# A state-space mixer: heads in pairs, zero rows in short products, first-half terms made head by head

**Trace summary.** How to read it: one execution, slowest core, us unless ns; L and a number is a source line. 1 busy time by engine, 2 the same in 40 slices (tenths; PEclk the granted TensorE clock), 3 DMA queues, 4 the chain that set the end, 5 groups by cost and what they waited for, 6 DMA issues and landing times. The chain is left out here.

```text
span 1192.0 us, 20582 instructions
## 1 busy us (share of the span) xinstructions
PE 1057.0 (89%) x7476; PEld 941.4 (79%) x7476; DVE 914.1 (77%) x2217; ACT 581.7 (49%) x1333; POOL 423.2 (35%) x306
## 2 busy tenths in 40 slices
PE   5699999999999999999999999999999665696840
PEld 4689989898989899989898999998989555564630
DVE  6897979797979697979797978888787758494530
ACT  5645545454546464545454545455554224373520
POOL 2332333333333333332414141414151510578864
PEclk9899999999999999999999999999999885697775
DMA  8000101011111111111101020202010041689874
GB/s 267 3 35 18 54 19 55 18 54 36 37 36 37 36 37 37 37 37 36 54 19 56 17 70 3 71 1 72 1 55 1 36 102 37 178 192 199 167 101 64
DMA packets 47060, 71.04 MB, mean 60 GB/s; under 512 B 12026, under 2 KB 18938, under 8 KB 46946
## 3 DMA queue, kind: packets, MB, share of 16 engines
q1 hardware_dynamic: 37650, 48.24, 12.6%
q0 software_dynamic: 9312, 21.52, 9.8%
HBM read 42.28 MB, written 28.51 MB: 59 GB/s over the span
## 5 line engine op out<-in xcount | busy, mean ns | idle before, releaser
L401 PE MATMUL bank<-uL,WH 128*128 128x256 f32 x1088 | 323.8, 298 | 10.0 <-ACT XC L735 9.7
L401 PE MATMUL bank<-uH,WH 128*128 128x256 f32 x1088 | 307.6, 283 | 0.0
L401 PE MATMUL bank<-uH,WL 128*128 128x256 f32 x1088 | 307.6, 283 | 0.0
L401 PEld LDWEIGHTS bank<-uL,WH 128*128 128x128 f32 x1088 | 206.7, 190 | 26.6 <-ACT XC L735 11.4
L401 PEld LDWEIGHTS bank<-uH,WL 128*128 128x128 f32 x1088 | 206.9, 190 | 1.4
L401 PEld LDWEIGHTS bank<-uH,WH 128*128 128x128 f32 x1088 | 206.7, 190 | 0.0
L1044 DVE SCALAR_TENSOR_TENSOR XC<-RAW,CW,XC 128x256 f32<-128x256 f32 x384 | 181.4, 539 | 0.0
L727 ACT COPY RAW<-bank 128x256 f32<-128x256 f32 x144 | 54.0, 375 | 169.0 <-DVE XC L1044 73.5
L751 ACT ACTIVATE SZ<-bank 128x256 f32<-128x256 f32 x128 | 48.4, 378 | 172.3 <-PE bank L401 167.9
L373 POOL TENSOR_TENSOR XC<-XC 128x512 f32<-128x512 f32 x48 | 62.3, 1297 | 154.6 <-ACT XC L787 152.3
L348 POOL TENSOR_TENSOR AH<-A1H,TAB 128x1024 fp32r<-128x1024 f32 x31 | 59.1, 1906 | 157.7 <-PE bank L521 145.1
(11 more groups left out here) (229 smaller groups left out, 2310.7 us busy)
## 6 DMA issues: line engine op xcount, KB each, us to landing
U<-u SPq DMA_DIRECT2D x16, 512.0 KB, 3.7
X<-u SPq DMA_DIRECT2D x16, 512.0 KB, 3.7
out<-X SPq DMA_DIRECT2D x16, 512.0 KB, 2.8
normed<-XN SPq DMA_DIRECT2D x16, 512.0 KB, 2.9
W<-w SPq DMA_DIRECT2D x12, 256.0 KB, 3.8
W<-w SPq DMA_DIRECT2D x24, 128.0 KB, 4.5
XC<-w_in SPq DMA_DIRECT2D x2, 512.0 KB, 6.1
XD<-w_in SPq DMA_DIRECT2D x2, 512.0 KB, 7.8
```

Of the source, the lines that this page charges most:

```text
L401: mm = nc.tensor.matmul(out, w[:, c, wcols], x[:, c, ucols], start=k == 0, stop=k == 3 * DC - 1)
```

**Starting point.**

- median of 3 runs: 1195.0 us (1193.59 to 1200.98)
- the profiled execution, its time: 1193.8 us
- its span: 1192.0 us
- mean granted TensorE clock: 0.937
- PE (TensorE matmul) busy: 1057.0 us, 89%
- PEld (weight load) busy: 941.4 us, 79%
- DVE (VectorE) busy: 914.1 us, 77%
- ACT (ScalarE) busy: 581.7 us, 49%
- POOL (GpSimd) busy: 423.2 us, 35%
- waits of PE between 400 and 630 us: none listed

**Computes.**

```python
zxbcdt = u @ W_in.T                       # z, x, B, C, dt
dt = softplus(dt + dt_bias)
x, B, C = split(silu(conv(xBC)))
A_dt = -exp(A_log) * dt                   # one scalar per token and head
Lmat = exp(segsum(A_dt))                  # decay inside a chunk, per head
Y_diag = einsum('bclhn,bcshn,bhcls,bcshp->bclhp', C, B, Lmat, x * dt)
states = ...                              # carried from chunk to chunk
Y_off = einsum('bclhn,bchpn,bhcl->bclhp', C, states, exp(A_cumsum))
y = (Y_diag + Y_off + x * D) * silu(z)    # then RMS norm, W_out
```

**Modification.**

1. `heads` takes two pairs of heads at once: first the terms inside the tile for both, then the carried terms, alternating between the two pairs and so between the upper and lower 64 rows. `heads(m, c, 0)` now covers pairs 0 and 1, `heads(m, c, 2)` pairs 2 and 3, and the gate pieces around them are placed anew.
2. Three groups of products with few rows (the turn of dt, 16 rows; `ecs`, 40 rows; C times B, 64 rows) take all 128 rows, with zeros in one of the operands. ScalarE makes the zero rows of BC in every block.
3. GpSimd's terms of the first tile of the next block are made ahead of the sums of squares of this one, and every term is made head by head with `tensor_scalar` (a 128x128 tensor times a scalar per row) where one `tensor_tensor` made all eight heads.

```diff
-        SEL = sb("SEL", [2 * HEADS, HEADS])
+        SEL = sb("SEL", [P, HEADS])
...
-        packR = sb("packR", [LO + HEADS, 4 * P], F32R)
+        packR = sb("packR", [P, 4 * P], F32R)
...
-        ECP = sb("ECP", [LO + HEADS, BT], F32R)
+        ECP = sb("ECP", [P, BT], F32R)
...
-        DTR = SN[0:2 * HEADS, 0:2, :].rearrange("p j l -> p (j l)")
+        DTR = SN[:, 0:2, :].rearrange("p j l -> p (j l)")
...
-            def step(n, b):
+            def spans(n, q):
                 pool.wait_ge(v_dt, (n + 1) * 2)
-                for q in range(Q):
-                    if last(n) and q == 1:
-                        pool.wait_ge(p_piece, BLOCKS * NC)
-                    elif not (known(n) and n == 0 and q == 0):
-                        pool.wait_ge(p_seg, (n * Q + q) * 2)
-                    for part, src in zip(terms(n, q), (A1H[b], A1L[b])):
-                        pool.tensor_tensor(
-                            part,
-                            src[:, q * HEADS:(q + 1) * HEADS].bitcast(F32).rearrange("p (h o) -> p h o", o=1).to_broadcast([P, HEADS, P]),
-                            up.rearrange("p (o l) -> p o l", o=1).to_broadcast([P, HEADS, P]), ALU.mult).then_inc(g_a, 1)
+                if last(n) and q == 1:
+                    pool.wait_ge(p_piece, BLOCKS * NC)
+                elif not (n == 0 and q == 0):
+                    pool.wait_ge(p_seg, (n * Q + q) * 2)
+                for part, src in zip(terms(n, q), (A1H[n % 2], A1L[n % 2])):
+
+                    for h in range(HEADS):
+                        op = pool.tensor_scalar(part[:, h, :], up, src[:, q * HEADS + h:q * HEADS + h + 1].bitcast(F32), None, ALU.mult)
+                    op.then_inc(g_a, 1)
...
             def both(n, b):
-                step(n, b)
+
+                spans(n, 1)
                 for s in range(2 * Q):
                     mix(n, s)
                 keep(n, b)
+                if n + 1 < BLOCKS:
+                    spans(n + 1, 0)
                 squares(n, b)
...
-                    mm = nc.tensor.matmul(YB[1][:, BT + q * P:BT + (q + 1) * P], BC[0:STATE, q * P:(q + 1) * P],
-                                          C2[0:STATE, q * P:(q + 1) * P], start=True, stop=True)
+                    mm = nc.tensor.matmul(YB[1][:, BT + q * P:BT + (q + 1) * P], BC[:, q * P:(q + 1) * P],
+                                          C2[:, q * P:(q + 1) * P], start=True, stop=True)
...
                 if g == 0:
+                    pe.wait_ge(g_m, (n + 1) * 4)
+                    pe.wait_ge(v_cd, (n + 1) * 2)
                     pe.wait_ge(v_s, n * 8 + 4)
-                elif g == 1:
                     pe.wait_ge(a_l, n * 4 + 4)
-                elif g == 2:
+                else:
                     pe.wait_ge(v_s, n * 8 + 8)
-                else:
                     pe.wait_ge(v_y, n * 4 + 1)
...
+                for s in (g, g + 1):
+                    for k, h in enumerate(pair(s)):
                         for q in range(Q):
...
+                            nc.tensor.matmul(HB[s][:, k * BT + q * P:k * BT + (q + 1) * P], XD[:, q, h * P:(h + 1) * P], M[:, q, h, :],
+                                             start=k == 0 and q == 0, stop=False)
...
+                for k in range(2):
+                    for q in range(Q):
+                        for s in (g, g + 1):
+                            h = pair(s)[k]
+                            half = slice(64 * (h % 2), 64 * (h % 2) + 64)
+                            mm = nc.tensor.matmul(HB[s][:, k * BT + q * P:k * BT + (q + 1) * P], S[b][q][half, h // 2, :],
+                                                  CD[half, h // 2, q * P:(q + 1) * P], start=False, stop=k == 1 and q == Q - 1)
+                            if k == 1 and q == Q - 1:
+                                mm.then_inc(p_y, 1)
...
                     heads(m, c, 0)
-                    heads(m, c, 1)
-                gate_pieces(0, 1)
+                gate_pieces(0, 1, 2)
                 if back:
                     heads(m, c, 2)
-                gate_pieces(2, 3)
+                gate_pieces(3)
                 if back:
                     project(m, 0)
-                    heads(m, c, 3)
                 gate_pieces(4, 5)
...
                     nc.scalar.activation(C2[STATE:P, :], BC[STATE:P, :], ACT.Silu)
+
+                    nc.scalar.mul(BC[STATE:P, :], BC[STATE:P, :], 0.0)
                     nc.scalar.activation(BC[0:STATE, :], BC[0:STATE, :], ACT.Silu).then_inc(a_silu, 1)
...
+            nc.vector.memset(DTR, 0.0).then_inc(v_zero, 1)
...
+                if front:
+                    x_steps(n, b, 0)
                 if back:
                     gated(m, c, 3)
                     low_part(m, c, 2)
                 if front:
-                    x_steps(n, b, 0)
                     x_steps(n, b, 1)
```

More of the change, by code:

```diff
@@ L173, in mixer @@
         stage_z = [flat(SZ)[:, 0:DI], flat(SZ)[:, DI:2 * DI], flat(XN), M_flat[:, DC * REST:DC * REST + DI]]
-        stage_pack, stage_low = flat(SM)[0:LO + HEADS, :], SN[:, 2, :]
+        stage_pack, stage_low = flat(SM), SN[:, 2, :]
         stage_out = [flat(XC[1])[:, 0:2 * DM], flat(X2), flat(CD), BD[:, :, :, :].rearrange("p q h s -> p (q h s)")]
@@ L201, in mixer @@
         v_max, a_exps, v_top, g_m, g_sq, g_part, a_gh, v_gl = (sem(x) for x in "v_max a_exps v_top g_m g_sq g_part a_gh v_gl".split())
-        g_a, g_passed, v_passed = (sem(x) for x in "g_a g_passed v_passed".split())
+        g_a, g_passed, v_passed, v_zero = (sem(x) for x in "g_a g_passed v_passed v_zero".split())
         block = ctx.enter_context(nc.Block())
@@ L286, in _ @@
                 sp.dma_start(t[:, :], src.rearrange("(o h) -> o h", o=1).to_broadcast([P, HEADS])).then_inc(d_small, 16)
-            sp.dma_start(SEL[:, :], table[0:2 * HEADS, C_SEL:C_SEL + HEADS]).then_inc(d_small, 16)
+            sp.dma_start(SEL[:, :], table[:, C_SEL:C_SEL + HEADS]).then_inc(d_small, 16)
             sp.dma_start(REVS[:, :], table[:, C_LIST + L_REV:C_LIST + L_REV + EXPERTS]).then_inc(d_small, 16)
@@ L291, in _ @@
                 sp.dma_start(stage_z[c], w_in[c * P:(c + 1) * P, 0:DI]).then_inc(d_wz[c], 16)
-            sp.dma_start(stage_pack, table[0:LO + HEADS, C_PACK:C_PACK + 4 * P]).then_inc(d_late, 16)
+            sp.dma_start(stage_pack, table[:, C_PACK:C_PACK + 4 * P]).then_inc(d_late, 16)
             sp.dma_start(stage_low, table[:, C_LOW:C_LOW + P]).then_inc(d_late, 16)
@@ L388, in _ @@
             pool.wait_ge(d_const, 16)
+            spans(0, 0)
             for n in range(BLOCKS):
@@ L543, in heads @@
             def heads(n, b, g):
-                pe.wait_ge(g_m, (n + 1) * 4) if g == 0 else None
-                pe.wait_ge(v_cd, (n + 1) * 2) if g == 0 else None
                 if g == 0:
+                    pe.wait_ge(g_m, (n + 1) * 4)
+                    pe.wait_ge(v_cd, (n + 1) * 2)
                     pe.wait_ge(v_s, n * 8 + 4)
-                elif g == 1:
                     pe.wait_ge(a_l, n * 4 + 4)
-                elif g == 2:
+                else:
                     pe.wait_ge(v_s, n * 8 + 8)
-                else:
@@ L556, in heads @@
                     pe.wait_ge(v_y, n * 4 + 1)
-                def within(first):
-                    for k, h in enumerate(pair(g)):
+                for s in (g, g + 1):
+                    for k, h in enumerate(pair(s)):
                         for q in range(Q):
-                            mm = nc.tensor.matmul(HB[g][:, k * BT + q * P:k * BT + (q + 1) * P], XD[:, q, h * P:(h + 1) * P], M[:, q, h, :],
-                                                  start=first and k == 0 and q == 0, stop=not first and k == 1 and q == Q - 1)
-                    return mm
@@ L566, in carried @@
[L566 to L572, removed]
@@ L697, in steps @@
                 at(act, g_s, n - 1)
-                nc.scalar.copy(DTR, IP[0][0:2 * HEADS, 0:BT]).then_inc(a_dtr, 1)
+                if known(n) and n == 0:
+                    act.wait_ge(v_zero, 1)
+                nc.scalar.copy(DTR[0:2 * HEADS, :], IP[0][0:2 * HEADS, 0:BT]).then_inc(a_dtr, 1)
             def normed(k, n, src, dst, done):
```

**After the run.** Change in run time: +8.3%.

The changed kernel takes 1296.12 us (median of 4 runs, 1294.9 to 1296.96) against 1196.2 us before: a ratio of 1.083, 95% interval 1.0793 to 1.0867. It is 100 us slower, where about 30 us less had been forecast.

A forecast was written before the change was run, and what follows sets the result against it. The prediction took TensorE to bound the mixer: 2.4 us a block saved, 36 us over 15 full steps, less 0.4 us a block given back, 6 us, so 1195 - 30 = 1165 us, range 1149 to 1187.

The forecast's parts named there:

- interleaving the heads: Carried terms of two head pairs on TensorE: 1.1 us less in the second half of the heads, 0.5 us in the first.
- zero rows: Three TensorE product groups with few rows, filled to 128: about 0.25 us saved for each, 0.8 us together.
- 2.4 us a block in all: TensorE's saving from interleaved head pairs and filled rows together, 36 us over 15 full steps.
- ScalarE's extra pass and the nearer gate piece: Another 64-row ScalarE pass, and the third gate product nearer the gating that frees its bank: 0.4 us a block lost, 6 us.
- GpSimd's part: Sixteen small GpSimd operations between two decay products about 6.6 us apart; said to matter only if TensorE begins to wait.
- the case in which they fit: The sixteen GpSimd operations at 0.3 us each fit between the two decay products.
- the case in which they do not fit: At 0.74 us each, sixteen take 11.8 us; TensorE waits about 5 us a block, about 1240 us; slower by over 1%: 0.07.

**Why the prediction was wrong.**

The main cause: GpSimd's terms are made by `tensor_scalar`, head by head, at 0.60 us each (median), 32 a block, and TensorE waits for them. With one `tensor_tensor` per head in its place and all else as in the change, the kernel took 1183.3 us in place of 1296.1. TensorE's waits for GpSimd are 61.0 us ahead of the third decay product (the first in a block that needs the second tile's terms) and 33.8 us ahead of the sums of squares, where the kernel before had neither.

- Forecast: interleaving the heads saves 1.6 us a block. It held. Two pairs take 2.97 us a half in the changed kernel; they took 3.54 us in the first half (489.48 to 493.02) and 2.07 + 2.07 us in the second (495.95 to 498.02, 503.80 to 505.87): 0.57 + 1.17 = 1.74 us.
- Forecast: zero rows save 0.8 us a block. The three groups went from 0.66, 0.53 and 0.64 us to 0.48, 0.36 and 0.46, which is 0.53 us, and the first product behind the 256-column group from 0.23 to 0.11: some 0.6 to 0.7 us, a little less than said.
- Forecast: 2.4 us a block in all. With GpSimd out of the way (one wide `tensor_scalar` for all heads, with the first head's scalar and so another decay) a full step took 54.85 us (514.63 to 569.48) against 57.9, 3.0 us less, and the kernel 1147.8 us against 1195.7. The estimate was low; the two terms above give 2.4 of the 3.0, and the rest was not assigned.
- Forecast: 0.4 us a block given back by ScalarE's extra pass and the nearer gate piece. In that same run TensorE lists no wait between 100 and 850 us: nothing was given back there. With one whole `tensor_tensor` for all heads, as in the kernel before, and all else as in the change, it lists 11.8 us of short waits for ScalarE and VectorE in these 750 us, about 0.9 us a block, and the kernel took 1180.4 us. So with GpSimd's old form the rest of the change was worth some 16 us, not 48; what part of that ScalarE's pass and the gate piece have in it no run shows.
- The step that failed: GpSimd's part stood in the sum with nothing. The prediction saw the danger and gave the condition (sixteen small operations in about 6.6 us; 0.74 us each would not fit, 0.3 us would), and then took the sum of the case in which they fit. They take 0.60 us at the median, 10.2 us for sixteen in the step looked at, and TensorE waits about 4 us a block. The profile before had the row to be warned by: 738 ns for 256 columns in the sum of squares says that such an operation is not nearly as cheap as its share of a whole one (1899 / 8 = 237 ns).
- The price put on the case in which they do not fit was also too low: about 1240 us at 0.74 us each, where 0.60 us gave 1296. It had only the wait ahead of the third decay product. It lacked the wait that the first tile's terms cause: they now stand ahead of the sums of squares (putting them behind again gave 1252.0 us, 44 us less), and it lacked the clock.

The account of one step of the changed kernel, from 528.04 to 590.83: 54.85 us of work (the step with the wide scalar form, which has no waits), 3.84 + 2.34 us of waits, and 1.76 us left. The stretch of 8 us behind the first wait ran at a granted clock of 0.79, which is 0.21 x 8 = 1.7 us. The following step (66.84 us) has 3.9 + 2.4 us of waits and 5.7 us left; four of the six stretches cut from it show a granted clock of 0.76 to 0.92. Over the whole run, 148 us lie between the wide scalar form and the changed kernel; the two waits are 95 of them. The other 53 fit the clock, 0.93 in place of 1.00 between 100 and 800 us (an estimate from these two figures: 49 us in these 700), but no run took the clock apart from the waits.

**What to carry to other kernels.**

Splitting an operation of an idle engine is safe only if the sum of the pieces fits between the two instructions of the busy engine that enclose it: take the price of the smallest like operation in the profile, not a share of the large one, and put the overrun into the sum. A busy share of 35% says nothing about that; the 6.4 us between two decay products did. And when a saturated TensorE begins to wait, count the clock behind the wait as well: here 95 us of waiting came with 53 us more, which fit the lower clock, though no run showed that share by itself.

**What the runs showed of the hardware.**

- On GpSimd `tensor_scalar` (one tensor and a scalar per row, fp32 to fp32r) is slower than `tensor_tensor` on broadcast operands at the same size: 604 against 400 ns for 128 columns, 2849 against 1902 ns for 1024 (medians). The Trainium skill, page "GPSIMD Engine Reference", section "4.1 Engine selection", has two-input operations about twice as slow as on VectorE and one-input ones roughly at line rate. By that the one-input form would be the cheaper one on GpSimd. Here the measurement goes the other way, 2.5 against 1.7 ns a column, and the measurement decides. The cause inside the engine is open: with a constant in place of the column of scalars an operation of 128 columns still took 531 ns.
- VectorE's three operations on BC, each with two tensors from SBUF, took 1.6 us each (mean) beside GpSimd's whole `tensor_tensor` of AL and the two of M behind it. Beside `tensor_scalar` they took about 0.5 us (480 ns with the wide one, 497 with those per head), and beside `tensor_tensor` per head 570 ns, so the length of the GpSimd operation counts too. They are 58 of the 112 us by which VectorE's busy time fell in the changed kernel (81.6 to 23.8 us), and this is probably why the slower wide scalar form gave the faster kernel: 1147.8 against 1180.4 us. Not all of VectorE ran free beside the wide scalar form: its copies of six columns into TAIL took 663 ns there in the mean, and 194 in the changed kernel. The Trainium skill, page "SBUF — State Buffer", section "Who interferes with whom", has a VectorE instruction with two SBUF inputs contend with a GpSimd instruction that reads SBUF. The 1.6 us agree with it; the 480 ns do not, since `tensor_scalar` reads SBUF too, and there the measurement decides.
- TensorE's clock fell to the 1.2 GHz level after 3.84 us of idle time (products of 512 columns start 0.43 us apart behind it, and 0.23 at the full clock). In the kernel before, with no waits between 400 and 630 us, it stood at 1.00.
